# Routing: chosen experts' counts lowered through the count matrix's diagonal, positions added in PSUM, the capacity test multiplied by the probability directly

**Trace summary.** How to read it: one execution, slowest core, us unless ns; L and a number is a source line. 1 busy time by engine, 2 the same in 40 slices (tenths; PEclk the granted TensorE clock), 3 DMA queues, 4 the chain that set the end, 5 groups by cost and what they waited for, 6 DMA issues and landing times. The chain is left out here.

```text
span 824.9 us, 12552 instructions
## 1 busy us (share of the span) xinstructions
PE 808.0 (98%) x3782; PEld 604.1 (73%) x3782; DVE 658.5 (80%) x1533; ACT 548.2 (66%) x1016; POOL 600.9 (73%) x469
## 2 busy tenths in 40 slices
PE   7899999999999999999999999999999999999997
PEld 4577878667677676677778777777777767888785
DVE  4887777898897998988777877978778889765664
ACT  3567677776657767679474884749666675777453
POOL 2158878767858677588777886877878787968775
PEclk9999999999999999999999999999999999999999
DMA  9062624425244063351554507255262534426553
GB/s 321 22 132 56 145 60 106 103 47 123 52 106 101 18 139 80 88 118 29 111 111 106 128 7 153 62 117 130 53 134 60 126 82 106 99 52 123 120 115 76
DMA packets 49331, 80.73 MB, mean 98 GB/s; under 512 B 3280, under 2 KB 14544, under 8 KB 48880
## 3 DMA queue, kind: packets, MB, share of 16 engines
q1 hardware_dynamic: 48976, 79.72, 42.1%
q10 hardware_dynamic: 288, 0.20, 0.1%
HBM read 75.19 MB, written 4.72 MB: 97 GB/s over the span
## 5 line engine op out<-in xcount | busy, mean ns | idle before, releaser
L490 POOL TENSOR_TENSOR m_h<-m_v,m_wb 128x512 f32<-128x512 f32 x256 | 347.8, 1369 | 128.5 <-DVE m_v L1222 50.9
L580 ACT ACTIVATE m_th<-pa 128x512 f32<-128x512 f32 x240 | 142.0, 595 | 144.9 <-PE pa L848 133.2
L1222 DVE TENSOR_TENSOR m_v<-m_th,pb 128x512 f32<-128x512 f32 x224 | 151.2, 677 | 35.3 <-ACT m_th L580 15.3
L844 PE MATMUL pa<-m_xh,w1h 128*128 128x512 f32 x272 | 149.2, 548 | 0.0
L337 POOL TENSOR_TENSOR m_hl<-m_h,m_hh 128x512 fp32r<-128x512 f32 x84 | 109.8, 1307 | 37.0 <-ACT m_hh L745 36.8
L745 ACT ACTIVATE m_hh<-m_h 128x512 fp32r<-128x512 f32 x171 | 107.0, 626 | 22.3 <-POOL m_h L490 21.4
L844 PE MATMUL pb<-m_xh,w3h 128*128 128x512 f32 x272 | 113.8, 418 | 1.0 <-DVE m_v L1222 0.8
L845 PE MATMUL pa<-m_xh,w1l 128*128 128x512 f32 x272 | 107.9, 397 | 0.0
L845 PE MATMUL pb<-m_xh,w3l 128*128 128x512 f32 x272 | 107.7, 396 | 0.0
L848 PE MATMUL pb<-m_xl,w3h 128*128 128x512 f32 x272 | 107.5, 395 | 0.0
L848 PE MATMUL pa<-m_xl,w1h 128*128 128x512 f32 x272 | 107.5, 395 | 0.0
(11 more groups left out here) (273 smaller groups left out, 1625.3 us busy)
## 6 DMA issues: line engine op xcount, KB each, us to landing
m_wb<-w_scratch SPq DMA_DIRECT2D x126, 512.0 KB, 6.8
x_sb<-in_x SPq DMA_DIRECT2D x8, 256.0 KB, 7.1
m_wb<-in_w SPq DMA_DIRECT2D x2, 1024.0 KB, 7.1
x_out<-x_sb SPq DMA_DIRECT2D x7, 256.0 KB, 6.8
u_scratch<-t_u SPq DMA_DIRECT2D x6, 256.0 KB, 2.5
t_u<-u_scratch SPq DMA_DIRECT2D x6, 256.0 KB, 2.8
f_kk<-in_w SPq DMA_DIRECT2D x1, 1024.0 KB, 10.0
w_scratch<-r_wT SPq DMA_DIRECT2D x16, 64.0 KB, 1.5
```

The costliest lines, as they stand in the source:

```text
L490: pool.tensor_tensor(hidden(g, p), gated(g, p), m_wb[:, p % (GRING * GP), :], ALU.mult).then_inc(sig["m_h"], 1)
L580: ins = act.activation(m_th[:, p % 2, :], pa[p % 2][:, :], ACT.Silu)
L844: pe.matmul(ps[:, :], high[:, p, :], xh, start=True, stop=False)
L1222: dve.tensor_tensor(gated(g, p), m_th[:, r, :], pb[r][:, :], ALU.mult).then_inc(sig["m_v"], 1)
```

**Old kernel.**

- time, median of 3 runs: 825.12 us (823.36 to 825.74)
- span of the profiled execution: 824.9 us
- TensorE (PE) busy: 808.0 us, 98%
- TensorE weight loads (PEld): 604.1 us, 73%
- VectorE (DVE) busy: 658.5 us, 80%
- GpSimd (POOL) busy: 600.9 us, 73%
- ScalarE (ACT) busy: 548.2 us, 66%

**Computes.**

```python
def _L0_ffn_ref(x, Wg, W1, W2, W3, Ws1, Ws2, Ws3):
    TOP_K = 4; CAP_FACTOR = 4
    xf = x.reshape(T, D)                        # T = 4096 tokens
    scores = softmax(xf @ Wg)                   # E = 32 experts
    weights, indices = top_k(scores, TOP_K)
    ...
    C = CAP_FACTOR * P // E                     # P = 4 T pairs, C = 2048
    for e in range(E):
        pos = jnp.nonzero(pair_expert == e, size=C, fill_value=P)[0]
        valid = pos < P
        ...
        w = jnp.where(valid, pair_weight[safe], 0.0)
        out = swiglu(xf[tok], W1[e], W2[e], W3[e]) * w[:, None]
        y = y.at[tok].add(out)
    return y + swiglu(xf, Ws1, Ws2, Ws3)
```

**Change tried.** The triangle matrix of the count gets 1 - 8193 = -8192 on its diagonal. A count of a chosen expert is then lower by 8193, and one that isn't chosen stays at zero or above. One comparison with 2048 - 8193 tells both whether the expert was chosen and whether it has room, so the separate product of selection and probability (r_ws) is left out, and the result is multiplied by the probability (r_p) itself. The sum of counts and carried count is written back to PSUM. GpSimd sets the diagonal once at the start, and TensorE's first product waits for it as well.

```diff
+CHOSEN = 8193.0
...
-        r_ws = sb("r_ws", [P, T, E])
-        r_pos = sb("r_pos", [P, T, E])
...
             pool.affine_select(out=spread[:, :, :], in_=spread[:, :, :], compare_op=ALU.is_ge, fill=0.0, base=H - 1,
                                pattern=[[-P, GP], [-1, P]], channel_multiplier=H).then_inc(sig["c_pool"], 1)
+            pool.affine_select(out=tri_b[:, :], in_=tri_b[:, :], compare_op=ALU.not_equal, fill=1.0 - CHOSEN, base=0,
+                               pattern=[[-1, P]], channel_multiplier=1).then_inc(sig["c_pool"], 1)
...
             keep_clock(6)
-            pe.wait_ge(sig["c_pool"], 13)
+            pe.wait_ge(sig["c_pool"], 14)
...
                     dve.tensor_scalar(r_sel[:, :, :], r_rep[:, :, 0:E], 0.0, None, ALU.is_lt).then_inc(sig["r_sel"], 1)
-                    dve.wait_ge(sig["r_sel"], q + 1)
-                    dve.tensor_tensor(r_ws[:, :, :], r_sel[:, :, :], r_p[:, :, 0:E], ALU.mult).then_inc(sig["r_ws"], 1)
                 if slot == (39, 40, 37, 44, 38, 39, 31, 32)[mode]:

                     dve.wait_ge(sig["r_cnt"], q + 1)
                     wait(dve, "r_carry", q)
-                    dve.tensor_tensor(r_pos[:, :, :], pq[:, 0:T * E].rearrange("p (t e) -> p t e", t=T),
-                                      r_carry[:, :].unsqueeze(1).broadcast_to([P, T, E]), ALU.add).then_inc(sig["r_pos"], 1)
+                    pos = pq[:, 0:T * E].rearrange("p (t e) -> p t e", t=T)
+                    dve.tensor_tensor(pos, pos, r_carry[:, :].unsqueeze(1).broadcast_to([P, T, E]),
+                                      ALU.add).then_inc(sig["r_pos"], 1)
                     dve.wait_ge(sig["r_pos"], q + 1)
-                    dve.wait_ge(sig["r_ws"], q + 1)
-                    dve.scalar_tensor_tensor(out=routed(q), in0=r_pos[:, :, :], scalar=float(CAPACITY),
-                                             in1=r_ws[:, :, :], op0=ALU.is_le, op1=ALU.mult).then_inc(sig["r_w"], 1)
+
+                    dve.scalar_tensor_tensor(out=routed(q), in0=pos, scalar=float(CAPACITY) - CHOSEN,
+                                             in1=r_p[:, :, 0:E], op0=ALU.is_le, op1=ALU.mult).then_inc(sig["r_w"], 1)
```

More of the change, by code:

```diff
@@ L233, in hybrid_kernel @@
             "r_stats r_mvs r_vedone r_rstd r_nm r_xn r_tr r_xT m_xh m_xl r_lgps r_mx r_lg r_ex r_sum r_ri r_p r_top r_pad r_rep "
-            "r_sel r_ws r_cnt r_pos r_w r_carry r_wTps r_wT w_out "
+            "r_sel r_cnt r_pos r_w r_carry r_wTps r_wT w_out "
             "c_w c_wb c_wbs m_a m_b m_th m_u m_v m_h m_hh "
```

**Forecast.** The prediction took TensorE to bound the kernel, busy 808 of 825 us with waits hidden in that. From 825.1 us it subtracted 4.6 us, a share of VectorE's 19.4 us, giving 820.5 us, between 815.0 and 825.5 us.

**Effect.** The edit hardly moved the run time (-0.38%).

The changed kernel takes 822.11 us (median of 16 runs, 819.99 to 824.32) against 825.02 us (median of 16, 823.36 to 827.68). The ratio is 0.9962, with a 95% interval from 0.9953 to 0.9972: about 3 us faster.

A forecast was written before the change was run, and what follows sets the result against it.

The forecast's parts named there:

- What VectorE would lose: Routing on VectorE: 14.1 us from 16 removed products plus 5.3 us from the capacity test, 19.4 us in all.
- Why the product was dear: Selection times probability on VectorE: two SBUF operands stretch it to the end of GpSimd's 1.3 us products; 882 ns each.
- a fixed share of the saving, about a quarter: Gate products behind the routing start earlier; of VectorE's 19.4 us, 19.4 x 0.24 = 4.6 us reach the kernel time.
- 41 us of waits and restarts: TensorE's first up-projection products into pa, 548 ns against 395 to 397: 272 x 0.15 us, part fixed restart, part waits.
- the added selection costs at most 0.3 us at the start: One small GpSimd instruction at the start; the product waiting for it feeds later work, so at most 0.3 us.
- The strongest way to the other side: VectorE stalls on the same GpSimd product at its next SBUF-only instruction, later stages shift: 829 us; chance of slower 0.09.

**Why the prediction was right in its direction and too high in its size.**

The prediction said 820.5 us, from 825.1 less 4.6 us; the ratio 0.9962 makes it 3.1 us. It put the chances at 0.66 for faster, and the kernel is faster by 0.38%.

**What VectorE would lose: right, 20.8 us measured against 19.4.** The prediction took the product of selection and probability at its whole 14.1 us, and the capacity test from 630 to 300 ns. The product is gone, the sum in PSUM takes 293 ns, and the test 388 ns. The last was mis-sized: 3.9 us saved in place of 5.3. It was taken from the position sum, of the same size at 0.28 us, but the test takes 0.29 us in the first routing alone, where its output lies in one piece, and 0.39 to 0.40 us in the others, where it writes every fourth element. The rest of the 20.8 us are other instructions that take less time where they now fall: the scaled row maxima a_nm lost 1.8 us (529 to 298 ns each), the variances r_ve 1.2 us, the low parts m_hl 1.1 us.

**Why the product was dear: right.** Before the change it took 1.13 to 1.27 us in ten of 16 routings and 0.29 us in the other six. A row sum over as many elements at the same place, with one SBUF operand, took 0.286 to 0.288 us in four of four routings where the product took 1.253 to 1.258 us. With the positions in SBUF the test took up to 1.17 us, with them in PSUM never more than 0.40 us. The Trainium skill, page "SBUF — State Buffer", section "Who interferes with whom", says that a VectorE instruction with two SBUF inputs contends with a GpSimd instruction that reads SBUF, and one with at most one SBUF input, outside the 2-port modes, doesn't. These runs agree, with 1.25 against 0.29 us. One SBUF operand alone was no safeguard, though: the selection, which turns float32 into bfloat16 and reads one, took 1.12 us in three routings before the change and 0.23 us in five others.

**That a fixed share of the saving, about a quarter, comes through: the step that failed.** 3.1 of 20.8 us are 15%, but a share is the wrong model. The prediction looked for all of it at the gates and at TensorE's first up-projection products, alike in every iteration. The traces of before and after put the gain of the routing into four iterations, 2 to 5, which took 214.05 us before and 211.45 us after; the ten behind them took 474.4 and 474.3 us. The kernels that put the product back show it:

| kernel | ratio to before | iterations 2 to 5 |
|---|---|---|
| before | | 214.05 us |
| only the opening's part of the change | 0.9996 | 214.17 us |
| changed, product put back in iterations 2 to 5 (5.0 us of VectorE) | 0.9988 | 214.36 us |
| changed, product put back in the other twelve (7.4 us of VectorE) | 0.9957 | 211.56 us |
| changed, a row sum in the product's place in 2 to 5 | 0.9936 | 211.08 us |
| changed, positions in SBUF | 0.9950 | 211.28 us |
| changed, diagonal waited for later | 0.9948 | 211.56 us |
| changed | 0.9962 | 211.45 us |

With the product put back in iterations 2 to 5 some 1.0 us of the gain is left (0.2 to 1.9 by its interval). Behind these iterations, to the end of the span, the eight traces lie between 473.0 and 474.7 us, and the shortest is of the kernel with the product put back there. A gain of some tenths behind them isn't excluded by that, and where the 1.0 us arises stays open.

The main cause of the measured gain is thus this: in each of four iterations the removed product had taken 1.26 us, TensorE waited for what stood right behind it, and with the product gone these iterations are 2.6 us shorter in all, of 3.1 us by the ratio. Behind it in VectorE's program stands the row maximum of the attention scores (a_mx), then the exponential on ScalarE (a_p), whose result TensorE transposes. Here are rows of iteration 3, before:

```profile
220.73 1.12 DVE L1369 TENSOR_SCALAR r_sel<-r_rep 128x128 bf16<-128x128 f32 x1
...
221.88 1.26 DVE L1371 TENSOR_TENSOR r_ws<-r_sel,r_p 128x128 f32<-128x128 bf16 x1
221.90 0.22 PE L948 MATMUL pv<-causal_b,ident_b 128*128 128x128 bf16 x1
...
223.06 0.61 DVE L1305 TENSOR_REDUCE a_mx<-pv 128x1 f32<-128x128 f32 x2
...
223.71 0.61 DVE L1309 TENSOR_SCALAR a_nm<-a_mx 128x2 f32<-128x2 f32 x1
...
224.35 0.37 ACT L619 ACTIVATE a_p<-pv,a_nm 128x128 f32<-128x128 f32 x1 [0.69 <-DVE a_nm L1309]
...
225.32 0.55 PE L961 MATMUL pu<-ident,a_p 128*128 128x128 f32 x3 [0.19 <-ACT a_p L619]
...
228.81 0.52 PE L961 MATMUL pu<-ident,a_p 128*128 128x128 f32 x3 [0.22 <-DVE x_sb L1319]
```

and after:

```profile
219.23 0.22 PE L949 MATMUL pv<-causal_b,ident_b 128*128 128x128 bf16 x1
...
219.49 0.62 DVE L1306 TENSOR_REDUCE a_mx<-pv 128x1 f32<-128x128 f32 x2 [0.30 <-PE pv L949]
...
220.14 0.21 DVE L1310 TENSOR_SCALAR a_nm<-a_mx 128x2 f32<-128x2 f32 x1
...
220.89 0.36 ACT L620 ACTIVATE a_p<-pv,a_nm 128x128 f32<-128x128 f32 x1
...
222.30 0.49 PE L962 MATMUL pu<-ident,a_p 128*128 128x128 f32 x3
...
222.43 0.69 DVE L1204 SCALAR_TENSOR_TENSOR m_th<-m_th,pa 128x512 f32<-128x512 f32 x1 [0.67 <-ACT m_th L583]
...
225.45 0.52 PE L962 MATMUL pu<-ident,a_p 128*128 128x128 f32 x3
```

Count from TensorE's product that completes the scores (221.90 before, 219.23 after). The row maximum starts 1.16 us behind it before and 0.26 us after, now after a wait of 0.30 us for the scores themselves, so an even earlier VectorE would gain nothing more at this instruction. The first group of transposes comes at 3.42 and 3.07 us, the second, for the next row maximum, at 6.91 and 6.22 us. That is 0.69 us less, and each of the iterations 2, 3, 4 and 5 is 0.5 to 0.7 us shorter. TensorE's waits ahead of these transposes in the whole span (us in all, times, longest), before:

```profile
PE pu L961 <- ACT a_p L619: 1.7, 5, 1.0
...
PE pu L961 <- DVE x_sb L1319: 0.9, 4, 0.2
```

and after:

```profile
PE pu L962 <- ACT a_p L620: 1.0, 1, 1.0
```

In iterations 2 to 5 that is 0.7 us for a_p and 0.9 us for x_sb before, and nothing after. These waits stand in all three traces with the product in these iterations and in none of the five without it.

Not all that VectorE gained there came through. The first gate behind a_nm starts 1.30 us earlier against the scores (2.33 us before, 1.03 us after), the next one only 0.68 us earlier (3.88 and 3.20 us): ahead of it VectorE now waits 0.67 us for ScalarE's m_th, the row at 222.43 us. It does so once in each of the four iterations, after (between 140 and 342 us):

```profile
DVE m_th L1204 <- ACT m_th L583: 2.7, 4, 0.7
```

and not before. The gain shows in the attention's steps; the means of the first up-projection products, where the prediction saw 41 us of waits and restarts and looked for it, were 548 and 418 ns before and 549 and 419 ns after. How much of these 41 us is waiting no run shows.

In the later iterations VectorE loses as much per routing, and nothing that can be seen comes of it. VectorE's waits between 345 and 745 us, before:

```profile
DVE m_hl L337 <- ACT m_hh L745: 20.0, 15, 3.2
...
DVE m_v L1222 <- ACT m_th L580: 10.9, 17, 1.5
DVE m_v L1222 <- POOL m_h L490: 4.9, 6, 1.5
```

and after (us in all, times, longest):

```profile
DVE m_hl L336 <- ACT m_hh L746: 22.6, 16, 3.2
DVE m_v L1223 <- ACT m_th L581: 16.8, 24, 1.5
...
DVE m_v L1223 <- POOL m_h L491: 8.8, 8, 1.7
```

VectorE waits 2.6 + 5.9 + 3.9 = 12.4 us longer for ScalarE and GpSimd: it comes to its gates earlier and stands idle there. The trace of before had told it: in its windows VectorE was busy 88 to 89% of the time between 150 and 350 us and 81 to 83% between 350 and 750 us, while TensorE showed 98% in the first and nearly 100% in the second. The prediction made no difference between these stages and spread the gain evenly. The Trainium skill, "Perfetto Trace Analysis", section "Identifying the Most-Contended Engine", warns that matmul busy time is no good measure of the distance to the roofline. The rows here agree in part: TensorE showed 98% busy, and removing an instruction of VectorE still gained 0.4%.

**That the added selection costs at most 0.3 us at the start: nothing speaks against it.** With only the opening's part of the change the ratio is 0.9996 (0.9984 to 1.0008), and with the wait for the diagonal moved to the first count it is 0.9948, not above the 0.9962 of the change. The first interval still has room for a cost of 0.7 us, so the 0.3 us fits and isn't pinned down.

**What the two traces overstate.** The profiled spans differ by 4.9 us. Of this, 1.7 us are there at the first weighting product (45.11 us before, 43.40 us after), ahead of any effect of the routing on the units. The source is a slow stretch of TensorE in the opening. Its windows show it by the granted clock, in the third column from the end of a row, before:

```profile
10.00:12.00 2.00, 1.74 (x3) 0.74 (x4) 1.17 (x1) 0.12 (x1) 0.00 (x0) 0.60 1.00 390
12.00:14.00 2.00, 2.00 (x12) 1.99 (x11) 0.00 (x0) 0.67 (x2) 0.00 (x0) 0.55 1.08 319
```

and after:

```profile
10.00:12.00 2.00, 1.53 (x8) 1.08 (x9) 0.92 (x1) 0.72 (x2) 0.00 (x0) 1.00 0.96 393
```

In the profiled execution of before, TensorE ran at its lower level (1.2 GHz) for some 3.4 us from 10.3 us on, after an idle wait of 1.0 us ahead of its first transposes at 8.83 us. That wait alone didn't bring it: with the diagonal waited for later TensorE sat idle there for 1.3 us, and the clock stayed at the full 2.4 GHz over the first 20 us. With the opening's part of the change alone the clock stayed there too, and the median did not follow. Nor does an early opening go with the change: the first weighting product came at 43.0 to 43.4 us in the traces of the changed kernel, of the opening alone, of the later wait and of the product in 2 to 5, and at 45.1 to 45.6 us with the product elsewhere, with the row sum and with the positions in SBUF, three kernels that have the same opening as the changed one. In these three, TensorE's products at that place took twice as long as well. The same products in the changed kernel and, in the second row, in the kernel with the product elsewhere:

```profile
10.47 1.10 PE L915 MATMUL pv<-a_xT,qk_m 128*128 128x512 f32 x2 [0.78 <-ACT a_xT L596]
```

```profile
10.47 2.05 PE L916 MATMUL pv<-a_xT,qk_m 128*128 128x512 f32 x2 [0.78 <-ACT a_xT L597]
```

The granted clock in the windows of these three is nevertheless 1.00, so here the lengths of the products tell of the slow stretch and that column doesn't. All four traces with the long products (1.92 to 2.05 us) open late, three of them with the added selection, and all four with the short ones (1.10 us) open early. So the 1.7 us are those of single executions, and aren't counted to the change. What brings the slow stretch stays open.

**The strongest way to the other side, that the stall only moves to the next instruction with two SBUF operands, and later stages shift so that the time ends at 829 us:** it didn't come. Of the followers, a_nm took 0.61 us before and 0.21 us after. Some stalls did move: the scan into t_aa went from a mean of 1262 to 1349 ns, 0.7 us over its eight uses.

**What to carry to other kernels.**

An instruction removed from an engine that isn't the bottleneck is worth what stands right behind it in its program, in those stages where the bottleneck waits for that. Look stage by stage at the next instruction and its followers, and cap the gain by the wait that comes last then (here VectorE's new wait of 0.67 us for ScalarE, which left 0.68 of 1.30 us); a share of the whole saving tells neither place nor size. A VectorE instruction that reads two SBUF operands can take as long as the GpSimd instruction beside it: 1.13 to 1.27 us in ten of 16 routings here in place of 0.29. Reading one operand from PSUM (the capacity test, never above 0.40 us) or taking a row sum of one operand (0.29 us) avoided that; the selection with one SBUF operand and a bfloat16 output did not (1.12 us).

**What wasn't expected.**

- The same 128x128 test takes 0.29 us where it writes one piece and 0.39 to 0.40 us where it writes every fourth element, both with an operand in PSUM. No run changed the output alone, so that it is the output stays an inference from 1 and 15 routings.
- Stretches within the program repeat closely from kernel to kernel: iterations 2 to 5 took 214.1 to 214.4 us in three kernels with the product there and 211.1 to 211.6 us in five without it, while the medians of whole runs carry some microseconds of spread. A stretch between two fixed points of the program told the cause apart more sharply than the timed rounds.
